# One change to a four-layer transformer on one core: the second attention with 45 symmetric features per head

### Which function is being tuned?

```python
def _L1_attn_ref(x, ln_w, ln_b, w_q, w_kv, w_o, theta):       # x: 4 x 1024 x 128, 16 heads of 8
    h = (x - mu) * jax.lax.rsqrt(var + EPS) * ln_w + ln_b
    q, k, v = heads of h @ w_q, h @ w_kv
    q, k = _rope(q, theta), _rope(k, theta)
    qk = jnp.einsum('bhkd,bhqd->bhkq', q, k) * HD ** -0.5
    attn = _taylor_softmax(qk)        # t = 1 + s + s*s/2, divided by its sum over the last axis
    wv = jnp.einsum('bhkq,bhqd->bhkd', attn, v)
    return wv @ w_o

x = _layernorm(x + _L0_attn_ref(x, ...))     # full softmax attention, 16 heads of 8
x = _layernorm(x + _L0_ffn_ref(x, ...))      # two layers of local attention and feed-forward
x = _layernorm(x + _L1_attn_ref(x, ...))     # the second attention
x = _layernorm(x + _L1_ffn_ref(x, ...))
```

### Which lines change?

- Each head gets 45 features for keys: 36 products (each unordered pair once), 8 linear, 1 constant. They lie side by side in FK, made by GpSimd; linear and constant parts ride along in one sum.
- Query features are made in transposed layout: a matmul with a table of zeros and ones (`forms`) gives q_i + q_j for each pair, and ScalarE squares it on the way out of PSUM. A matmul with a fixed matrix (`mixer`) turns the sums for products into sums for those squares.
- The query projection is done in transposed layout too, with a second copy of the weights whose neighbours are swapped (`wswap`); key rotation and query rotation use tables of their own.
- Angles, sines, the transposed rotation tables, `forms` and `mixer` are made in the heads phase, at its start.
- The heads units and the sequences of the second attention are written out instead of looped, except for the loop of SyncE's queue in the heads phase. The second attention's step b mixes the read-out of sequence b, the features of b + 1 and the norm of b + 2 in one fixed order per engine. All eight chunks of x are loaded at the start and kept (before, x was loaded twice); the last scaling of the norms moves from VectorE to ScalarE.

The core of the diff (`angles` holds the instructions of the old `tables`; what is removed from the second attention is seen in the kernel above):

```diff
-PW = 2 * SQ2
+QUADS = HD * (HD + 1) // 2
...
+    def sines(self, act):
+
+        nc, rt, trig = self.nc, self.rt, self.trig
+        act.wait_ge(self.tables_ready, 1)
+        nc.scalar.activation(trig[:, :, :, :], self.ang[:, 2:4], ACT.Sin).then_inc(self.trig_ready, 1)
+        act.wait_ge(self.trig_ready, 1)
+        for z, scale in ((0, float(HD) ** -0.5), (1, 1.0)):
+            for e in range(2):
+                nc.scalar.mul(rt[:, 2 * z, :, e:HD:2], trig[:, 1], scale).then_inc(self.rope_ready, 1)
+                nc.scalar.mul(rt[:, 2 * z + 1, :, e:HD:2], trig[:, 0], scale if e else -scale).then_inc(self.rope_ready, 1)
+
+    def spread_rows(self, pool):
+
+        pool.wait_ge(self.rope_ready, 8)
+        for z in range(2):
+            one = self.rt[:, z].rearrange("p t (a d) -> p t a d", a=1)
+            self.nc.gpsimd.tensor_copy(self.rows[:, z], one.broadcast_to([P, S // P, H, HD])).then_inc(self.spread, 1)
...
+    def take_rows(self, act, n, z, half, bank):
+
+        act.wait_ge(self.rope_turned, n + 1)
+        self.nc.scalar.copy(self.rope[:, z, half * CH:(half + 1) * CH], bank).then_inc(self.rope_taken, 1)
...
+    def build_forms(self, pool):
+
...
+            su.done(nc.gpsimd.tensor_tensor(u[:, :, 24:28], e[:, :, 0:HD:2], e[:, :, 1:HD:2], ALU.add))
+            su.done(nc.gpsimd.tensor_copy(u[:, :, 28:36], e))
+            su.done(nc.gpsimd.tensor_copy(u[:, :, 36:44], e))
...
+    def finish_mixer(self, pool):
+
+        nc, mixed = self.nc, self.mixed
+        F = QUADS + HD + 1
+        pool.wait_ge(self.mix_taken, 1)
+        m = self.mixer[:, 0:2 * F].rearrange("p (r f) -> p r f", r=2)
+        nc.gpsimd.tensor_tensor(m[:, :, 28:36], m[:, :, 28:36], mixed[:, 0:16].rearrange("p (r f) -> p r f", r=2), ALU.add)\
+            .then_inc(self.mixer_ready, 1)
+        nc.gpsimd.tensor_tensor(m[:, :, 44:45], m[:, :, 44:45], mixed[:, 16:18].rearrange("p (r f) -> p r f", f=1), ALU.add)\
+            .then_inc(self.mixer_ready, 1)
...
-            def __init__(self, i, u):
-                self.n = 2 * R * i + u
-                self.z = u % 2
-                self.h = R * i + u // 2
-                self.j = u // 2 % R
-                self.round = i + u // 2 // R
-                self.known = self.n if isinstance(i, int) else None
+            def __init__(self, n):
+                self.n, self.z, self.h = n, n % 2, n // 2
+                self.j, self.round = self.h % R, self.h // R
...
-        def units(eng, emit, banks=None):
-
-            def at(i, u):
-                emit(Unit(i, u), Unit(i, u - 1), Unit(i, u + 1), Unit(i, u + 2))
-            at(0, 0)
-            turns = (UNITS - 3) // (2 * R)
-            if banks:
-                banks.turn()
-            with eng.Fori(0, turns) as i:
-                for u in range(1, 2 * R + 1):
-                    at(i, u)
-            if banks:
-                banks.turn()
-            for u in range(1, UNITS - 2 * R * turns):
-                at(turns, u)
+        def units(emit):
+
+            for u in range(UNITS):
+                emit(Unit(u), Unit(u - 1), Unit(u + 1), Unit(u + 2))
...
+                kept.spread_rows(pool)
+                kept.build_forms(pool)
+                part_neg(Unit(0))
+                kept.finish_mixer(pool)
+                units(unit)
+                norm(Unit(UNITS - 1))
...
+                        if m.n == 0 and q >= ROWS - 8 and q % 2:
+                            n = (q - ROWS + 8) // 2
+                            kept.turn_rows(pe, n // 2, n % 2, pS[n // 2][:, n % 2, :])
                     if m.n == 0:
+                        kept.turn_source(pe, pO[:, 0:32])
                         pe.wait_ge(kept.ident_in, 16)
                         turn_neg(m, TOPS)
+
+                pe.wait_ge(kept.rope_taken, 4)
+                pe.wait_ge(kept.mix_taken, 1)
...
                 kept.load_ident(act, a)
+                kept.sines(act)
                 load(act, 1, 1, K, k_parts, 1)
...
+                for n in range(4):
+                    kept.take_rows(act, n, n // 2, n % 2, pS[n // 2][:, n % 2, :])
+                kept.take_source(act, pO[:, 0:32])
                 pass_tops(TOPS)
...
+                kept.angles(dve)
...
+                def square_k(m):
+                    pool.wait_ge(k_added, m.c + 1)
+                    f = FK[:, m.b % 2, m.tiles, :, :].rearrange("p t h d -> p (t h) d")
+                    n = CT * H
+                    k = f[:, :, QUADS:QUADS + HD]
+                    nc.gpsimd.tensor_tensor(f[:, :, 0:16].rearrange("p n (x y) -> p n x y", x=4),
+                                            k[:, :, 0:4].rearrange("p n (x a) -> p n x a", a=1).broadcast_to([P, n, 4, 4]),
+                                            k[:, :, 4:8].rearrange("p n (a x) -> p n a x", a=1).broadcast_to([P, n, 4, 4]), ALU.mult)
+                    for z in range(2):
+                        nc.gpsimd.tensor_tensor(f[:, :, 16 + 4 * z:20 + 4 * z].rearrange("p n (x y) -> p n x y", x=2),
+                                                k[:, :, 4 * z:4 * z + 2].rearrange("p n (x a) -> p n x a", a=1).broadcast_to([P, n, 2, 2]),
+                                                k[:, :, 4 * z + 2:4 * z + 4].rearrange("p n (a x) -> p n a x", a=1).broadcast_to([P, n, 2, 2]),
+                                                ALU.mult)
+                    nc.gpsimd.tensor_tensor(f[:, :, 24:28], k[:, :, 0:HD:2], k[:, :, 1:HD:2], ALU.mult)
+                    nc.gpsimd.tensor_tensor(f[:, :, 28:36], k, k, ALU.mult).then_inc(fk_ready, 1)
+
+                def step(b):
+                    run(b, (power_in, 0, 2), (add_q, 0, 1), (add_k, 0, 1), (square_k, 0, 1), (add_q, 1, 1), (power_in, 1, 2), (add_k, 1, 1),
+                        (square_k, 1, 1), (power_out, 0, 0), (power_out, 1, 0))
...
+                def make_q(m):
+                    pe.wait_ge(ht_ready, m.c + 1)
+                    reach(pe, q_spun, m.c)
+                    reach(pe, ot_ready[1], m.c - 2)
+                    reach(pe, a_ready, 2 * (m.c - 2))
+                    for z, w in enumerate((wqkv[:, 0:D], kept.wswap[:, :])):
+                        last = nc.tensor.matmul(pM[z][:, :], w, HT[:, m.u, :], start=True, stop=True)
+                    last.then_inc(q_made, 1)
...
+                def form(m, n):
+                    if n == 0:
+                        pe.wait_ge(q_ready, m.c + 1)
+                    reach(pe, ft_ready, PH * m.c + n - 1)
+                    quarter, par = UP[n] // 2, UP[n] % 2
+                    rows = slice(32 * quarter, 32 * quarter + 32)
+                    nc.tensor.matmul(pF[n % 2][:, :], kept.forms[rows, par, :], QR[rows, m.u, :], start=True, stop=True).then_inc(formed, 1)
+
+                def gather(m):
+                    pe.wait_ge(fk_ready, m.c + 1)
+                    pe.wait_ge(v_taken, m.c + 1)
+                    if m.j == 0:
+                        reach(pe, z_ready, m.b)
+                    for t in range(m.j * CT, (m.j + 1) * CT):
                         for g in range(2):
                             for c in range(4):
...
+                                a = 4 * g + c
+                                last = nc.tensor.matmul(pZ[VW * c:VW * c + VW, 2 * FORMS * g:2 * FORMS * (g + 1)], VA[:, m.b % 2, t, a, :],
+                                                        FK[:, m.b % 2, t, 2 * a:2 * a + 2, :].rearrange("p h f -> p (h f)"),
+                                                        start=(t == 0 and g == 0), stop=(t == NT - 1), skip_group_check=True)
+                    last.then_inc(z_made, 1)
...
+                def mix_z(m):
+                    pe.wait_ge(zc_ready, m.b + 1)
+                    nc.tensor.matmul(pZ[:, 0:2 * P], kept.mixer[:, :], ZC[:, :], start=True, stop=True).then_inc(z_mixed, 1)
+
+                def read_out(m, g):
+                    pe.wait_ge(ft_ready, PH * (m.c + 1))
+                    pe.wait_ge(z_ready, m.b + 1)
+                    if g == 0:
+                        reach(pe, q_spun, min(m.c + 3, CHUNKS))
+                        reach(pe, ot_ready[1], m.c)
+                    else:
+                        pe.wait_ge(ot_ready[0], m.c + 1)
+                    for c in range(4):
+                        last = nc.tensor.matmul(pM[0][VW * c:VW * c + VW, :], Z2[:, 4 * g + c, :], FT[:, m.u, 4 * g + c, :], start=True, stop=True)
+                    last.then_inc(o_made, 1)
+
+                def turn_out(m, g):
+                    pe.wait_ge(ot_ready[g], m.c + 1)
+                    reach(pe, a_ready, 2 * m.c + g)
+                    for t in range(CT):
+                        last = nc.tensor.transpose(pM[1][:, t * P:(t + 1) * P], OT[:, g, t * P:(t + 1) * P], ident[:, :])
+                    last.then_inc(o_turned, 1)
...
+                def step(b):
+                    run(b, (turn_h, 0, 1), (make_q, 0, 1), (make_kv, 0, 1), (turn_h, 1, 1), (read_out, 0, 0, 0), (form, 0, 1, 0),
```

(133 more changed lines are left out.)

719 lines of the change are left out of this document (311 added, 408 removed).

### What did one profiled run look like?

One profiled execution on the slowest core, in us unless ns is written; L12 is line 12 of the kernel. 1 busy time (PEld: TensorE's weight loads), 2 busy tenths in 40 slices (PEclk: granted clock), 3 DMA queues, 4 the chain that ended last, 5 costly groups with the idle time before them and its releaser, 6 DMA issues. The chain is left out here.

```text
span 1985.8 us, 47332 instructions
## 1 busy us (share of the span) xinstructions
PE 1652.9 (83%) x15985; PEld 885.3 (45%) x15985; DVE 1578.8 (80%) x3175; ACT 1222.8 (62%) x2506; POOL 780.0 (39%) x516
## 2 busy tenths in 40 slices
PE   6699999999999996499999596999995843676777
PEld 3122322322322324266666363666663533566645
DVE  7699989998999974599999464999994967777556
ACT  5088878887888884298888422988884110332311
POOL 3011121121121323588888224888882333332101
PEclk8599999999999998699999897999998966887889
DMA  5122110000100002100000120000002220010022
GB/s 168 42 76 73 40 42 18 18 18 20 27 24 18 18 2 62 34 22 24 22 21 22 46 80 22 22 24 24 20 22 57 80 64 22 2 32 22 23 69 70
DMA packets 141049, 74.93 MB, mean 38 GB/s; under 512 B 50978, under 2 KB 135772, under 8 KB 140636
## 3 DMA queue, kind: packets, MB, share of 16 engines
q1 hardware_dynamic: 139068, 71.72, 12.9%
q10 hardware_dynamic: 1824, 1.12, 0.2%
HBM read 51.56 MB, written 20.98 MB: 37 GB/s over the span
## 5 line engine op out<-in xcount | busy, mean ns | idle before, releaser
L763 DVE TENSOR_REDUCE hd_top<-hd_pX 128x1 f32<-128x512 f32 x1024 | 624.8, 682 | 52.6 <-PE hd_pX L616 51.5
L736 ACT ACTIVATE hd_E<-hd_pS 128x1024 f32<-128x1024 f32 x512 | 524.5, 1024 | 101.5 <-PE hd_pS L632 76.5
L616 PE MATMUL hd_pX<-l_K,l_Q 48*128 48x512 bf16 x1024 | 348.5, 400 | 28.3 <-DMA l_Q<-q_parts 22.8
L649 PE MATMUL hd_pO<-hd_E,l_V 128*32 128x256 f32 x4096 | 330.7, 395 | 16.5 <-ACT hd_O L711 16.3
L632 PE MATMUL hd_pS<-l_Q,l_K 50*128 50x512 bf16 x1024 | 314.6, 388 | 6.7 <-issue 6.7
L567 POOL TENSOR_TENSOR hd_inv<-hd_OS,hd_minus 128x16 f32<-128x16 f32 x32 | 92.8, 2901 | 465.7 <-ACT hd_OS L724 452.8
L1175 ACT ACTIVATE w_pS<-w_pS,w_nb 128x128 f32<-128x128 f32 x512 | 178.0, 360 | 29.9 <-DVE w_nb L1262 29.8
L1209 POOL TENSOR_TENSOR w_C<-w_C,w_N 128x1024 f32<-128x1024 f32 x64 | 151.0, 2359 | 107.6 <-DVE w_N L1238 107.6
L1220 POOL TENSOR_TENSOR w_inv<-w_ss,w_mhalf 128x16 f32<-128x16 f32 x64 | 186.2, 2910 | 7.1
L649 PEld LDWEIGHTS hd_pO<-hd_E,l_V 128*32 128x32 f32 x4096 | 82.1, 108 | 175.6 <-issue 126.0
L632 PEld LDWEIGHTS hd_pS<-l_Q,l_K 50*128 50x128 bf16 x1024 | 59.6, 94 | 203.3 <-issue 196.8
(11 more groups left out here) (212 smaller groups left out, 3124.4 us busy)
## 6 DMA issues: line engine op xcount, KB each, us to landing
l_Q<-q_parts SPq DMA_DIRECT2D x192, 32.0 KB
l_K<-k_parts SPq DMA_DIRECT2D x168, 32.0 KB
m<-w_Y SPq DMA_DIRECT2D x64, 64.0 KB, 1.6
f_H<-m SPq DMA_DIRECT2D x32, 128.0 KB
f_X<-m SPq DMA_DIRECT2D x16, 256.0 KB, 3.1
q_parts<-pj_ptq SPq DMA_DIRECT2D x8, 384.0 KB, 2.5
k_parts<-pj_ptk SPq DMA_DIRECT2D x8, 384.0 KB
pj_X<-in_L_attn_embedding_dram SPq DMA_DIRECT2D x8, 256.0 KB, 3.1
```

Of the source, the lines that this page charges most:

```text
L616: nc.tensor.matmul(px[:, :], Q[m.j][rows, m.z, b, t * P:(t + 1) * P], K[m.j][rows, b, k * 512:(k + 1) * 512], start=True, stop=True).then_ ...
L649: last = nc.tensor.matmul(pO[VW * b:VW * b + VW, cols], V[n.j][:, b * NT + g, :], E[g % SLOTS][:, b, cols], start=(g == 0 and half == 0), ...
L736: nc.scalar.activation(E[g % SLOTS][:, 2 * k:2 * k + 2, :], pS[k][:, :, :], ACT.Exp).then_inc(exped[k], 1)
L763: nc.vector.tensor_reduce(top2[m.z][:, ROW_ORDER[q], k:k + 1], pX[slot][:, :], AX.X, ALU.max).then_inc(topped, 1)
```

### What were the times without the change?

| what | before |
|---|---|
| median of 3 runs | 1988.06 us (1985.4 to 1990.63) |
| the profiled execution, time | 1987.57 us |
| its span | 1985.8 us, 47332 instructions |
| granted TensorE clock, mean | 0.912 |
| heads phase, first and last start of the row maxima (L763) | 65.7 and 732.8 us |
| second attention, first memset (L1690) | 1618.9 us |
| second attention, first and last sum of features (L1766) | 1678.9 and 1863.8 us |
| second attention, last store issued (L1678) | 1898.1 us |

### What was predicted before the run?

The second attention, about 280 us, was taken as filled by no engine, its four sequences adding serial phases. Sum: 1988 - 60 (second attention) - 10 (loop turns) + 5 (heads start), about 1922 us, 8 times in 10 between 1897 and 1953.

### What happened to the run time?

Faster: a run takes 5.5% less time than it did.

The changed kernel takes 1879.47 us (median of 4 runs, 1877.34 to 1882.55) against 1987.32 us before (4 runs). The ratio is 0.9454, 95% interval 0.9437 to 0.9472: 108 us less, where the forecast had 66.

What follows compares the result with a forecast made beforehand.

Steps and rivals of the forecast that it cites:

- the term of 46 us for a step of the new second attention: New second attention: TensorE about 46 us per sequence, so three steps of 46 us within the stage's 220 us.
- What bounds the old stage: Old second attention: no engine fills it; four sequences, about 60 us apart, add serial phases rather than overlap them.
- the 86.7 us of all 64: Old second attention: key products count 86.7 us on VectorE, which the change takes off that engine.
- The sum for the new stage: New second attention: 12 us to first normalized chunk, 40, three steps of 46, 27, 3 for the store: 220 us.
- 17 were for the query features: New second attention, TensorE: 64 matmuls of 512 columns, two instructions each at 0.53 us, 17 us per sequence at most.
- The old stage's length: Old second attention, from set-up at 1618.9 us to last store at 1898.1 us: about 280 us.
- the 10 us for two turns of the loop: Heads stage: writing the units out removes two loop turns, each with about 5 us missing on VectorE; 10 us gained.
- the 5 us given back: Heads stage start: angle chain, sine and transposes now stand before the first tops and return about 5 us.
- The way to a slower end: Second attention: fixed orders over four mutually waiting queues, step 65 us; heads start loses 10 more; about 2005 us; slower 0.04.

### Why was the prediction right in its direction and wrong in its size?

**The main cause.** In the old program TensorE waited for VectorE: 52.0 us over the three steps between sequences. VectorE made the key products, and in those steps it stood still for about 37 us behind GpSimd's query products. The chain of evidence: leaving out the query products of three sequences took 41.4 us off the old program, leaving out the key products too took 58.7 us off, and then its step (the time from one sequence to the next) was 39.3 us, where the changed program has 39.1 and the old one 59.9. The change removes both. It puts other feature work in their place, and only its mixed order hides that work: the same instructions in serial order (all features of a sequence, then its read-out) ran a step of 62.0 us and 1947.0 us in all, instead of 1879.5. About 10 of those 22.9 us a step are TensorE's longer busy time, at a granted clock of 0.75 to 0.78 instead of 0.86 to 0.96; the rest is its standing still.

**The step that failed.** It is the term of 46 us for a step of the new second attention: it measured 39.1, since TensorE's work in it, forecast at 46 us, was 36.2. By the traces the gain is 110.2 us, where the forecast's terms add up to 65 (its sum gives 1923 us, not 1922). Of the 45 us between them 32.7 lie in the new second attention (21 of these in its three steps), 8.7 in the heads phase, and the rest is 1.5 us of the old stage's length and 2.3 us in other stages.

**What bounds the old stage: half right, and without effect on the sum.** The forecast said that no engine fills the stage and that its sequences add serial phases. No engine does: a step of 60.6 us holds 44.0 to 46.6 us of VectorE and 40.6 of TensorE. But the serial order was not what cost the time, since the same order without the products has a step of 39.3 us. The sum did not suffer, as it took the old stage's length from the trace. The rows beside the forecast pointed there: 18.44 us of VectorE in a window of 20, and key products of 1418 ns in the mean. The shortest and the median one take 676 and 684 ns, the longest 7503. Timelines of the kernel before, VectorE and then GpSimd (start us, us, engine, line; a row can hold several instructions):

```profile
1758.93 0.29 DVE L2060 TENSOR_TENSOR la_A<-la_pZ,la_rec 128x128 f32<-128x128 f32 x1
1759.13 9.30 DVE L1970 TENSOR_TENSOR la_KK<-la_KR 128x512 f32<-128x512 f32 x4
1768.37 0.24 DVE L2058 RECIPROCAL la_rec<-la_pZ 128x16 f32<-128x16 f32 x1
```

```profile
1759.39 7.30 POOL L1708 TENSOR_TENSOR la_QQ<-la_QR 128x4096 f32<-128x4096 f32 x1 [12.93 <-PE la_pF L1799]
```

Four key products take 9.30 us, instead of 2.7, while one query product runs for 7.30, and the reciprocal that TensorE waits for comes behind them. A standstill of this kind counts as busy time: it is seen in the spread of one instruction's durations (min/median/max ns):

```profile
L1970 DVE TENSOR_TENSOR la_KK<-la_KR x64: 676/684/7503, 1645.9 to 1852.9; 128x512 f32<-128x512 f32 x64
```

48 of these instructions, in the three steps, took 70.1 us; at 0.684 us each they would be 32.8, which leaves 37.3 us of standstill. Cutting each query product of the old program into 16 shorter instructions, with all work kept, left no key product over 1.1 us and took 39.7 us off: the length of one GpSimd instruction was what cost the time. The forecast took the 86.7 us of all 64 for work, and it counted the query products only as GpSimd's load, not as a stop for VectorE.

The Trainium skill, page "SBUF — State Buffer", section "Who interferes with whom", says that a VectorE instruction with two SBUF inputs contends with a GpSimd instruction that reads SBUF, and that the order of issue decides which of them blocks. The traces agree: GpSimd instructions of 7.15 us in the mean made waits of up to 6.8 us, and those of 0.6 us made waits of 0.4 (1.095 instead of 0.684 us).

Two SBUF inputs are not the only case. The scaling of N reads one tensor from SBUF and two numbers per partition, and one of its instructions stood as long, beside the first query product:

```profile
L1931 DVE TENSOR_SCALAR la_N<-la_X,la_mv,la_rstd x32: 333/341/7030, 1625.8 to 1800.9; 128x128 f32<-128x128 f32 x32
```

**The sum for the new stage: 33 us too long.** The forecast had "12 us to the first normalized chunk, 40 for the first features at a low clock, three steps of 46, 27 for the last read-out, 3 for the store", 220 us in all. Measured from the first memset at 1603.3 us: 44.8 us to the first masked sums (52 forecast), three steps of 39.1 (46 forecast, 21 us too much over three), 25.2 for the end (30 forecast), 187.3 in all. The mis-sized term is the step. Of its 46 us of TensorE, 17 were for the query features ("at most", with their instructions one behind the other); these took 13.4, as neighbours overlap. That leaves 29 for the other matmuls, which took 22.8; how the 29 were added up is not on record, so why they were too many stays open. TensorE was busy for 36.2 us a step, not 46. The overlap, in TensorE's timeline of the kernel after (start us, us; two instructions make one matmul of the query features, and neighbours use other rows of the array and another PSUM bank):

```profile
1654.52 1.12 PE L1922 MATMUL la_pF<-la_QR,kept_forms 32*128 32x512 f32 x2
1655.57 0.66 PE L1964 MATMUL la_pM<-kept_ident,la_OT 128*128 128x128 f32 x4
...
1659.57 1.13 PE L1922 MATMUL la_pF<-la_QR,kept_forms 32*128 32x512 f32 x4
1660.65 1.11 PE L1903 MATMUL la_pM<-la_HT,kept_wqkv 128*128 128x512 f32 x2
```

One such matmul holds TensorE for 1.05 us until the next work starts, and two neighbours together for 1.08.

In kind the forecast was right, as far as the trace shows: TensorE is the fullest engine of the new step. What the engines waited for, kernel after, between 1650 and 1767 us (us in total, times, longest):

```profile
DVE la_rec L2115 <- PE la_pM L1964: 31.0, 11, 8.9
ACT la_FT L2027 <- PE la_pF L1922: 26.3, 23, 2.3
...
PE la_pM L1903 <- ACT la_HT L2015: 2.9, 3, 1.2
```

VectorE and ScalarE wait for TensorE, and TensorE itself stands still for 2.9 us a step (39.1 less 36.2).

**The old stage's length was right:** about 280 us in the forecast, 281.5 by the windows of the trace.

**The start of the second attention.** Of the 23.5 us gained there (72.0 to 48.5 us up to the first masked sums), the trace shows 8.5 us of angle tables (1628.0 to 1636.5 us), 10.9 us of key products, and two standstills behind query products. No run took them apart, and they overlap with other waits; with the query products cut into pieces the old program began its steps 7.5 us earlier, counted from the first memset.

**The heads phase: the 10 us for two turns of the loop were near, the 5 us given back were too many.** With the heads units written out and nothing else changed the program is 12.4 us faster (in its trace the phase ends 15.3 us earlier). With the angle chain, the sine and the transposes at its start, the phase ends 1.6 us later than that, a difference within the spread of the traces. The angle chain lies where VectorE stood anyway: before, it waited 15.7 us ahead of its first row maximum, and the chain now runs in that gap, from 53.2 to 59.8 us.

The Trainium skill, page "Runtime: NRT & Kernel Launch", section "Instruction fetch mechanics", says that a taken branch whose target lies outside the pages already fetched has to wait for a fetch. The trace shows a pause that would fit, and no run here shows that a fetch made it: at the first turn TensorE's weight loads stood for 3.79 us with nothing in the profile to wait for. Behind the pause the granted clock was 0.50, the level of 1.2 GHz, from 284 to 288 us, and a matmul took 0.60 us instead of 0.39; that belongs to the price of a turn.

**The way to a slower end**, a step of 65 us by four mutually waiting queues, did not come. Its "about 2005 us" needs four steps longer by 19 us; with the three steps of the forecast's own sum it would be 1989. A step of such length is possible: in serial order it is 62.0 us. The written order avoids it, because the wait of one sequence is filled with the matmuls of another.

### What carries over to other kernels?

Look at the spread of one instruction's durations, not only at its mean: if the longest is ten times the median, as here, search for the other engine that runs at that moment, and price that engine's instruction as if it were on the path. Where such standstills show, cut the long instruction: cutting GpSimd's query products into short pieces was worth 39.7 us here with all work kept; leaving them out in three of four sequences brought 41.4. New work costs nothing only if the order hides it, so price a schedule by the work of its fullest engine, with overlapping matmuls counted once, and try the serial order as the other end.

### What did the runs show of the hardware that was not expected?

A small instruction waits as long as a large one. A VectorE product of 8 elements a row, 155 ns by itself, took up to 6782 ns beside a query product of GpSimd. Timelines of the kernel after, VectorE and then GpSimd, show that one with an input in PSUM passes:

```profile
1624.05 0.16 DVE L2080 SCALAR_TENSOR_TENSOR la_shift<-la_mv,la_rstd 128x4 f32<-128x4 f32 x1
1628.22 0.69 DVE L2086 TENSOR_TENSOR la_CQ<-la_pM,kept_rope 128x512 f32<-128x512 f32 x1 [4.00 <-PE la_pM L1903]
...
1631.86 1.23 DVE L2080 SCALAR_TENSOR_TENSOR la_shift<-la_mv,la_rstd 128x4 f32<-128x4 f32 x1 [1.10 <-POOL la_rstd L1841]
```

```profile
1624.06 2.05 POOL L1868 TENSOR_TENSOR la_FK<-la_FK 128x1024 f32<-128x1024 f32 x1
...
1627.95 1.04 POOL L1877 TENSOR_TENSOR la_FK<-la_FK 128x512 f32<-128x512 f32 x1
...
1631.80 1.27 POOL L1860 TENSOR_TENSOR la_FK<-la_CK,la_SK 128x512 f32<-128x512 f32 x1
```

At 1628.22 us the product that reads PSUM (la_CQ<-la_pM) takes its usual 0.69 us while GpSimd's L1877 runs. At 1631.86 us the small `shift`, both inputs in SBUF, starts 0.06 us behind GpSimd's addition of 1.27 us and takes 1.23 us; at 1624.05, started 0.01 us ahead of GpSimd's product, it took 0.16.

TensorE's granted clock differed with the order of the work. Over a step it was 0.80 to 0.83 of full speed before, 1.00 in the old order without products, 0.86 to 0.96 after, and 0.75 to 0.78 in the serial order. Full speed is the level of 2.4 GHz, and a mean below 1 says that part of the step ran at 1.2. Some falls came behind a pause: in the serial order TensorE had no work from 1674.6 to 1677.6 us, and the next 3 us ran at 0.50. But not every pause brought one. In the kernel after TensorE twice waited 0.77 us at the same place of a step: behind the wait that ended at 1664.4 us the clock stayed at 1.00, and behind the one that ended at 1703.8 it fell to 0.50. Without products TensorE was busy for only 1.37 us of the 3 from 1724.3, at 1.00 before and behind. What brings a fall stays open here.
